# A fused attention and mixture-of-experts kernel: values stationary in four column tiles, probabilities normalised ahead of their transposes

## The diff under test

The value product swaps its operands: the values of one group, 128 by 32, are the weights, in one of four column tiles of the array, and the transposed probabilities stream through, so that the result already has features on partitions. The probabilities are therefore normalised before their transposes: VectorE sums them (`prob_sum`) and takes the reciprocals, GpSimd multiplies (`norm_probs`). ON, its transposes and the stage `o` go; both halves of the value product run together, their bank is split into OT_hi and OT_lo in the same step and then takes the output projection. ScalarE's copy of the values goes: they are loaded straight into VB, and X, the context and the values are loaded pair by pair. The weights are prepared in two steps instead of three.

```diff
-            return dict(ln=i + 2, nxt=i + 1, s=i, v=i - 1, o=i - 2, m=i - 3, u=i - 4, d=i - 5)
+            return dict(ld=i + 4, ln=i + 2, nxt=i + 1, s=i, v=i - 1, m=i - 2, u=i - 3, d=i - 4)
 ...
+            def load_values(p):
+                if not isinstance(p, int) or p > 0:
+                    sp.wait_ge(pv_done, 2 * p)
 ...
                 for n in range(2):
+                    for b in range(2):
+                        sp.dma_start(VB[64 * n:64 * n + 64, b, :, n, :],
+                                     ctx_keys[:, bass.ds(2 * p + b, 1), :]
+                                     .rearrange("k b (g d) -> k (b g) d", g=NG)).then_inc(v_in, 16)
 ...
+                if ld is not None:
+                    if not isinstance(ld, int) or ld > EARLY:
+                        sp.wait_ge(x_in, 16 * (ld - EARLY))
+                        sp.wait_ge(ctx_in_, 16 * (ld - EARLY))
+                    sp.dma_start(X[:, bass.ds(ld, 1), :], x_rows[:, bass.ds(ld, 1), :]).then_inc(x_in, 16)
+                    sp.dma_start(CTX[:, bass.ds(ld, 1), :], ctx_rows[:, bass.ds(ld, 1), :]).then_inc(ctx_in_, 16)
+                if v is not None and s is not None:
+                    load_values(s)
 # TensorE
-                pe.wait_ge(probs, 2 * p + b + 1)
+                pe.wait_ge(pn_ready, 2 * p + b + 1)
 ...
-                    m = pe.transpose(tb[:, g * P:(g + 1) * P], PR[:, b, g * P:(g + 1) * P], ident[:, :])
+                    m = pe.transpose(tb[:, g * P:(g + 1) * P], PN[:, b, g * P:(g + 1) * P], ident[:, :])
 ...
-                    m = pe.matmul(PV[:, (NG * b + g) * w:(NG * b + g + 1) * w], PT[:, b, g * P:(g + 1) * P],
-                                  VB[:, NG * b + g, :, :].rearrange("p h d -> p (h d)"), start=True, stop=True)
+                    m = pe.matmul(PV[32 * g:32 * g + 32, b * P:(b + 1) * P], VB[:, b, g, :, :].rearrange("p h d -> p (h d)"),
+                                  PT[:, b, g * P:(g + 1) * P], start=True, stop=True)
 ...
-                    for b in range(2):
-                        mm = pe.transpose(T[0][:, b * P:(b + 1) * P], ON[:, b, :], ident[:, :])
-                    mm.then_inc(o_t, 1)
 ...
                     values(v, 0)
+                    values(v, 1)
 ...
                     up_piece(u, 2)
-                if v is not None:
-                    values(v, 1)
+                if d is not None:
+                    down_half(d, 1)
 ...
-                    acc = SB[0][:, 0:D]
+                    acc = PV[:, 0:D]
 ...
-                if d is not None:
-                    down_half(d, 1)
 # ScalarE
+                if v is not None:
+                    act.wait_ge(pv_done, 2 * v + 2)
+                    act.activation(OT_hi[:, :, :, :].rearrange("p a b t -> p b a t"),
+                                   PV[:, 0:2 * P].rearrange("p (b a t) -> p b a t", b=2, a=2), ACT.Copy).then_inc(ot_hi, 1)
                 if nxt is not None:
                     q_evac(nxt)
 ...
-                    v_copy(s)
 # VectorE
+            def prob_sum(p, b):
 ...
+                dve.tensor_reduce(pden[:, b, :], PR[:, b, :].rearrange("p (h k) -> p h k", k=KEYS), AX.X,
+                                  ALU.add).then_inc(pden_ready, 1)
+            def prob_rec(p, b):
+                dve.wait_ge(pden_ready, 2 * p + b + 1)
+                dve.reciprocal(prec[:, b, :], pden[:, b, :]).then_inc(prec_ready, 1)
 ...
-                    dve.tensor_tensor(ON[:, :, :].rearrange("p b (h d) -> p (b h) d", d=HD), pv[:, :, 0:HD],
-                                      rec[:, :].unsqueeze(2).to_broadcast([P, 2 * NG * 2, HD]), ALU.mult).then_inc(on_ready, 1)
 # GpSimd
+            def norm_probs(p, b):
+                pool.wait_ge(prec_ready, 2 * p + b + 1)
 ...
+                pool.tensor_tensor(PN[:, b, :].rearrange("p (h k) -> p h k", k=KEYS), PR[:, b, :].rearrange("p (h k) -> p h k", k=KEYS),
+                                   prec[:, b, :].unsqueeze(2).to_broadcast([P, 8, KEYS]), ALU.mult).then_inc(pn_ready, 1)
 ...
                 if ln is not None:
                     rsqrt(ln, ag1, var1_ready, rs1, rs1_ready)
+                if s is not None:
+                    norm_probs(s, 0)
                 if u is not None:
                     weigh(u, 0)
+                if s is not None:
+                    norm_probs(s, 1)
```

More of the change, by code:

```diff
@@ L47, in xattn_moe_kernel @@
     assert S == 64 and KEYS == 64 and D == 256 and HD == 16 and NH == 16 and B == 2 * PAIRS and E == 32
-    EARLY, MID = 4, 6
-    assert PAIRS > 6
+    EARLY = 4
+    assert PAIRS > 12
     x_rows = x.rearrange("(p b) s d -> (b s) p d", b=2)
@@ L68, in xattn_moe_kernel @@
         CTX = sb("CTX", [P, PAIRS, DK])
-        V2 = sb("V2", [P, B, DK])
         WU_hi = sb("WU_hi", [P, KC, UW], F32R)
@@ L104, in xattn_moe_kernel @@
         PT = sb("PT", [P, 2, 512])
-        VB = sb("VB", [P, 2 * NG, 2, VW])
-        rec = sb("rec", [P, 2 * NG * 2])
-        ON = sb("ON", [P, 2, P])
+        PN = sb("PN", [P, 2, 512])
+        VB = sb("VB", [P, 2, NG, 2, HD])
+        pden = sb("pden", [P, 2, 8])
+        prec = sb("prec", [P, 2, 8])
         OT_hi = sb("OT_hi", [P, 2, 2, S], F32R)
@@ L140, in xattn_moe_kernel @@
         ctx_early = sem("ctx_early")
[L141 to L146, removed]
+        x_in = sem("x_in")
+        ctx_in_ = sem("ctx_in_")
+        v_in = sem("v_in")
         bias_in = sem("bias_in")
@@ L156, in xattn_moe_kernel @@
         identr_ready = sem("identr_ready")
-        consts_zero = sem("consts_zero")
+        vb_zero = sem("vb_zero")
         consts_ready = sem("consts_ready")
@@ L168, in xattn_moe_kernel @@
         pv_done = sem("pv_done")
-        o_t = sem("o_t")
         wc_done = sem("wc_done")
@@ L182, in xattn_moe_kernel @@
         sub_ready = sem("sub_ready")
-        rec_ready = sem("rec_ready")
-        on_ready = sem("on_ready")
+        pden_ready = sem("pden_ready")
+        prec_ready = sem("prec_ready")
         ot_lo = sem("ot_lo")
@@ L223, in xattn_moe_kernel @@
         cs_ready = sem("cs_ready")
-        vb_ready = sem("vb_ready")
+        pn_ready = sem("pn_ready")
         aw_ready = sem("aw_ready")
@@ L255, in stages @@
         def stages(i):
-            return dict(ln=i + 2, nxt=i + 1, s=i, v=i - 1, o=i - 2, m=i - 3, u=i - 4, d=i - 5)
-        FILL = 6
-        LAST = PAIRS + 5
+            return dict(ld=i + 4, ln=i + 2, nxt=i + 1, s=i, v=i - 1, m=i - 2, u=i - 3, d=i - 4)
+        FILL = 5
+        LAST = PAIRS + 4
         PREP = [[range(0), range(0), range(0, 2)]]
-        for i in range(1, 4):
-            a = 6 * i - 4
-            PREP.append([range(a, a + 2), range(a + 2, a + 4), range(a + 4, a + 6)])
+        for i in range(1, 3):
+            a = 8 * i - 6
+            PREP.append([range(a, a + 3), range(a + 3, a + 6), range(a + 6, a + 8)])
         NONE = [range(0)] * 3
@@ L277, in schedule @@
                 at(i)
-            with eng.Fori(0, PAIRS - 2 - FILL) as t:
+            with eng.Fori(0, PAIRS - 4 - FILL) as t:
                 step(**stages(t + FILL), prep=NONE)
-            for i in range(PAIRS - 2, LAST):
+            for i in range(PAIRS - 4, LAST):
                 at(i)
@@ L284, in first, with streamed @@
             return isinstance(p, int) and p == at
+        def streamed(p):
+            return p is not None and (not isinstance(p, int) or p >= EARLY)
         @block.sync
@@ L290, in load @@
                 sp.dma_start(t[:, a:b, :], rows[:, a:b, :]).then_inc(arrived, 16)
-            def load_values(a, b, arrived):
+            def load_values(p):
+                if not isinstance(p, int) or p > 0:
+                    sp.wait_ge(pv_done, 2 * p)
+                else:
+                    sp.wait_ge(vb_zero, 1)
                 for n in range(2):
-                    sp.dma_start(V2[64 * n:64 * n + 64, 2 * a:2 * b, :], ctx_keys[:, 2 * a:2 * b, :]).then_inc(arrived, 16)
+                    for b in range(2):
+                        sp.dma_start(VB[64 * n:64 * n + 64, b, :, n, :],
+                                     ctx_keys[:, bass.ds(2 * p + b, 1), :]
+                                     .rearrange("k b (g d) -> k (b g) d", g=NG)).then_inc(v_in, 16)
             load(X, x_rows, 0, EARLY, x_early)
@@ L310, in _ @@
                              .rearrange("a (h i) k -> (a i) h k", h=2)).then_inc(gu_in, 16)
-            load(X, x_rows, EARLY, MID, x_mid)
-            load(CTX, ctx_rows, EARLY, MID, ctx_mid)
             for g in range(G):
@@ L315, in _, with step @@
                              .rearrange("a (c o) i -> (a o) c i", c=KC)).then_inc(dn_in, 16)
[L316 to L320, removed]
+            load_values(0)
+            def step(ld, ln, nxt, s, v, m, u, d, prep):
+                if ld is not None:
[6 more added lines that the diff above has]
+                    load_values(s)
                 if d is not None:
@@ L366, in values @@
                 if b == 0:
-                    pe.wait_ge(vb_ready, 2 * p + 2)
```

(86 more changed lines are left out.)

4 lines of the change are left out of this document (removed).

## The computation

```python
# x: 64 x 64 x 256, ctx: 64 x 64 x 64; 16 heads of 16 in 4 groups; 32 experts, 8 merged groups, inner size 96
def xattn(q, k, v, Wc, bc):
    qh = q.reshape(b, s, 4, 4, 16).transpose(0, 2, 3, 1, 4)
    kh = k.reshape(b, s, 4, 16).transpose(0, 2, 1, 3)       # v likewise
    probs = softmax(einsum('bghsd,bgtd->bghst', qh, kh) / 4)
    out = einsum('bghst,bgtd->bghsd', probs, vh)
    return out.transpose(0, 3, 1, 2, 4).reshape(b, s, 256) @ Wc.T + bc

def ffn(x):                                                  # x: tokens x 256
    probs = softmax(x @ gate_weight.T)
    top_val, top_idx = top_k(probs, 8); top_val /= top_val.sum(-1)
    w_tg = top_val @ one_hot(merge_groups[top_idx], 8)
    gate, up = split(einsum('th,goh->tgo', x, gate_up_proj[dominant_experts]))
    y = einsum('tgi,ghi->tgh', silu(gate) * up, down_proj[dominant_experts])
    return einsum('tg,tgh->th', w_tg, y)

x = x + xattn(layernorm(x), ctx, ctx, Wc, bc)
x = x + ffn(layernorm(x))
```

## Baseline

| | |
|---|---|
| time, median of 3 runs (lowest to highest) | 440.15 us (439.56 to 440.71) |
| the profiled execution, its own time | 441.17 us |
| its span | 439.4 us |
| PE, matmuls | 413.3 us, 94% |
| PE, weight loads | 406.0 us, 92% |
| DVE (VectorE) | 343.2 us, 78% |
| ACT (ScalarE) | 293.9 us, 67% |
| POOL (GpSimd) | 198.9 us, 45% |
| the same up-projection matmul in two following steps | 249.69 us and 262.10 us: 12.41 us a step |

### Its profile

One profiled execution on the slowest core, in us unless ns is written; L12 is line 12 of the kernel. 1 busy time (PEld: TensorE's weight loads), 2 busy tenths in 40 slices (PEclk: granted clock), 3 DMA queues, 4 the chain that ended last, 5 costly groups with the idle time before them and its releaser, 6 DMA issues.

```text
span 439.4 us, 11088 instructions
## 1 busy us (share of the span) xinstructions
PE 413.3 (94%) x3122; PEld 406.0 (92%) x3122; DVE 343.2 (78%) x1179; ACT 293.9 (67%) x850; POOL 198.9 (45%) x299
## 2 busy tenths in 40 slices
PE   0598799999999999999999999999999999999995
PEld 0497789999999999999999999999999999999995
DVE  3658888788988888888878887888888888786772
ACT  1668777776677667776677677766776677754441
POOL 3410364545455554445455544444455545333533
PEclk9859999999999999999999999999999999999998
DMA  5699700000000000000000000000000000000000
GB/s 124 160 204 281 160 1 14 2 12 12 12 12 12 12 12 12 0 12 12 12 12 12 12 12 12 0 12 12 12 12 12 12 12 8 6 13 13 24 13 25
DMA packets 27457, 14.52 MB, mean 33 GB/s; under 512 B 17554, under 2 KB 27442, under 8 KB 27442
## 3 DMA queue, kind: packets, MB, share of 16 engines
q1 hardware_dynamic: 27298, 14.21, 13.6%
q10 hardware_dynamic: 144, 0.13, 0.1%
HBM read 10.14 MB, written 4.19 MB: 33 GB/s over the span
## 4 chain that ended last, share of the span: by engine, by line
PE 87%; SPq 3%; DVE 3%; ACT 2%; issue 2%; DMA 1%; POOL 1%; POOLq 0%; DVEq 0%
PE PV L371 11%; PE U L385 11%; PE U L387 10%; PE U L386 10%; PE SB L353 7%; PE T L361 6%; PE SB L403 5%; PE SB L404 5%; PE SB L405 5%; PE T L396 5%; PE T L336 2%; PE SB L512 2%; PE SB L510 2%; PE SB L511 2%; PE T L498 2%
## 5 line engine op out<-in xcount | busy, mean ns | idle before, releaser
L856 POOL TENSOR_TENSOR GW<-GT,WG 128x384 f32<-128x384 f32 x64 | 53.0, 828 | 105.3 <-DVE WG L781 75.1
L385 PE MATMUL U<-WU_hi,X_hi 128*128 128x384 f32 (+1 forms) x256 | 94.7, 370 | 0.0
L828 POOL TENSOR_TENSOR rs<-ag,half 128x1 f32<-128x1 f32 x64 | 35.3, 551 | 115.4 <-DVE ag L646 115.3
L387 PE MATMUL U<-WU_hi,X_lo 128*128 128x384 f32 (+1 forms) x256 | 87.2, 341 | 0.0
L386 PE MATMUL U<-WU_lo,X_hi 128*128 128x384 f32 (+1 forms) x256 | 87.0, 340 | 0.0
L860 POOL TENSOR_TENSOR AW<-AU,GW 128x384 f32<-128x384 f32 x64 | 64.6, 1009 | 8.6 <-DVE AU L680 2.2
L564 ACT ACTIVATE GT<-U 128x192 f32<-128x192 f32 x128 | 42.0, 328 | 36.3 <-PE U L387 36.3
L371 PEld LDWEIGHTS PV<-VB,PT 128*128 128x128 f32 x512 | 65.7, 196 | 0.0
L556 ACT ACTIVATE PR<-SM 128x512 f32<-128x512 f32 x64 | 40.7, 637 | 35.6 <-DVE SM L672 35.6
L371 PE MATMUL PV<-VB,PT 128*128 128x34 f32 x512 | 64.3, 271 | 0.0
L550 ACT ACTIVATE KT<-T 32x256 fp32r<-32x256 f32 x128 | 48.2, 376 | 14.3 <-PE T L343 13.2
(11 more groups left out here) (85 smaller groups left out, 996.3 us busy)
## 6 DMA issues: line engine op xcount, KB each, us to landing
out<-X SPq DMA_DIRECT2D x32, 128.0 KB, 1.7
X<-in_x SPq DMA_DIRECT2D x1, 3328.0 KB, 19.4
V<-in_ctx SPq DMA_DIRECT2D x2, 896.0 KB, 11.0
GU_raw<-in_L_ffn_gate_up_proj SPq DMA_DIRECT2D x8, 192.0 KB, 3.6
CTX<-in_ctx SPq DMA_DIRECT2D x1, 832.0 KB, 17.3
DN_raw<-in_L_ffn_down_proj SPq DMA_DIRECT2D x8, 96.0 KB, 4.1
X<-in_x SPq DMA_DIRECT2D x1, 512.0 KB, 6.3
WC_raw<-in_L_xattn_Wc SPq DMA_DIRECT2D x4, 64.0 KB, 4.5
```

Source lines behind the costliest of these rows:

```text
L385: pe.matmul(o, X2_hi[:, k, :], WU_hi[:, k, cols], start=(k == 0), stop=False)
L387: m = pe.matmul(o, X2_lo[:, k, :], WU_hi[:, k, cols], start=False, stop=(k == KC - 1))
L856: pool.tensor_tensor(GW[:, cols].rearrange("p (g i) -> p g i", i=I), GT[:, cols].rearrange("p (g i) -> p g i", i=I), WG[:, n * h:(n + 1) * ...
```

## On the chip

New time over old: 1.0041, so close to no change.

The changed kernel takes 441.24 us (median of 14 runs, 440.39 to 443.31) against 439.73 us (14 runs, 439.17 to 440.73) for the kernel before. The ratio worked out from all these runs is 1.0041, with a 95% interval of 1.0026 to 1.0055: slower by 0.4% (the two medians by themselves lie 0.3% apart).

What follows compares the result with a forecast made beforehand. TensorE's own work was taken as the bound, with VectorE taking over; 32 steps times 0.3 to 0.4 us (11 us), plus 3 us for fill and drain, less 4 us for loads and waits, gave 430 us, range 416 to 446.

Steps and rivals of the forecast that it cites:

- TensorE would need 11.1 to 11.3 us a step: TensorE, steady step of 12.4 us: value products fall from 1.63 to 0.5 to 0.7 us, ON's two transposes (0.2 us) go.
- VectorE would take over as the bound: Steady step: VectorE, close behind TensorE at 10.2 us, becomes the bound; TensorE's 1.2 us are mostly not collected.
- VectorE would be busy for 11.1 us, and a step come to 11.9 to 12.1: VectorE: two sums of 0.66 us and small reciprocals, less a 0.42 us multiply, add 0.9 us; small gaps complete the step.
- That only TensorE and VectorE bound the step: Steady step: TensorE's own work bounds it before the change, VectorE after; no other bound was named.
- GpSimd has room: GpSimd: two products over 512 elements, 1.3 us each, raise it from 6.0 to 8.7 us a step, still with room.
- Value loads in small pieces have time: Value loads: they become many small pieces, with a whole step to arrive.
- One stage less would give 3 us, loads and tighter waits cost 4: Whole kernel: one shorter stage in fill and drain gains perhaps 3 us; loads and tighter waits cost 4 us.
- Slower if the column tiles ran one after another and chains grew: Value products stay near 1.7 us, longer VectorE and GpSimd chains delay transposes: 12.6 us a step, 446 us; slower 0.23.

## Review

### Why the prediction was wrong

The prediction was 430 us, faster by 2%; measured were 441.24 us against 439.73, slower by 0.4%. The main cause of the missing gain: TensorE's work fell by 1.2 us a step, but two other bounds stood at almost the length of the old step. One is VectorE's queue, 11.5 us of work, 0.6 us of waiting for a tanh and 0.3 us of small gaps; the other is a closed chain through the down projection and the keys, which the new order on TensorE had lengthened. A step takes 12.40 us instead of 12.41. With ScalarE's tanh alone moved ahead of the exponentials the kernel took 437.7 us, with the transposes of the keys alone moved ahead of the second half of the down projection 442.4, with both 422.7: each bound hid the other.

- **TensorE would need 11.1 to 11.3 us a step.** Right. With sums, reciprocals and multiplies left out and the keys' transposes moved ahead, the step was 11.16 us and TensorE 99% busy. The value products fell from 1.63 to 0.57 us, within the 0.5 to 0.7 forecast. The two transposes of ON were put at 0.2 us; the distance between starts in the trace of before is 0.13 (250.64 to 250.77 us). The Trainium skill, "TensorEngine Tiling (Array Packing)", section "Key Properties", says that different tiles can load and multiply in parallel; the 0.57 us for sixteen instructions of 128 columns agree.
- **VectorE would take over as the bound.** Right in kind. Its queue holds the step of the changed kernel: it is 48% of the chain that ended last; issuing the value products twice, 0.44 us a step, lengthened it by 0.09 us, and moving the keys ahead alone left it at 12.41.
- **VectorE would be busy for 11.1 us, and a step come to 11.9 to 12.1.** This step failed. It was busy for 11.5 us (278.84 of 300 us, times the step of 12.40), and with 0.6 us of waiting for the tanh and 0.3 us of small gaps that is 12.40. By the distance between starts the two sums (0.60 us each) and reciprocals (0.11 each) less the multiply into ON and its reciprocal (0.42 and 0.29) come to 0.7 us more, less than the 0.9 forecast. Put at nothing was what GpSimd does to VectorE's old instructions. The selection went from 185 to 573 ns beside one of the new products, and XS, the low part of the normed input, from 426 to 644 ns beside GW, an old product that it now meets: together 0.6 us a step (0.40 and 0.23 by the distance between starts). 10.2, 0.7 and 0.6 are the 11.5 us measured. The 0.4 us by which 11.1 fell short are as much as the 0.3 to 0.4 us a step that the sum had counted on. That they alone would have given the gain isn't shown: with the selection moved away from GpSimd's product it took 183 ns again, the next instruction was stretched in its place, from 402 to 676 ns, and of the 0.25 us of VectorE's time that this freed the step gave 0.06.
- **That only TensorE and VectorE bound the step.** This failed too, unseen. The change put the second half of the down projection, 1.2 us of TensorE, ahead of the transposes of the keys. Behind these come ScalarE's four KT copies (1.54 us), XS, the norm's statistics, the scores' maxima and subtraction, the tanh and AT_lo, the low part of the gated product, on which that half waits. With the normalisation left out this chain was closed and held the step at 11.86 us; with the keys' transposes put back ahead the step was 11.16. With the normalisation in, the second bound takes in more: with only the tanh moved it closed over two steps in 24.45 us, and with only the sums and reciprocals left out in 24.02 us, from GpSimd's second multiply through TensorE's queue with both halves of the down projection, the keys, the scores, the tanh and the router back to GpSimd. That is why leaving out sums and reciprocals (1.4 us of VectorE's queue) gave only 0.38 us a step, 428.3 us in all.
- **GpSimd has room.** Right for its load: 8.1 us a step against 8.7 forecast, as the products over 512 elements took 1.04 us each and not 1.3. TensorE's wait for the second of them (0.45 us a step) wasn't what held the changed kernel: without the second multiply it was gone, and the kernel still took 437.9 us. But GpSimd is a link of the second bound, and how much a shorter product would give there no run shows.
- **Value loads in small pieces have time.** Right: each landed in 2.1 us (median) and was issued some 9 us before its product; the profile shows no wait of the value products for a transfer in the steady loop.
- **One stage less would give 3 us, loads and tighter waits cost 4.** Neither shows: the first pair was finished 3.4 us earlier, and the last eight took 2.9 us longer, 0.5 us gained in all against 1 us lost in the sum. What made the last pairs slower wasn't tried.
- **Slower if the column tiles ran one after another and chains grew.** The tiles ran side by side; the side was right by the longer chains alone, and far from the 446 us.

What stays open: the 0.4% itself. The changed kernel's profiled execution was the fastest of 14, and its span is no longer than that of before; where its other runs, up to 443.3 us, lose time no trace here shows. How much of the 22% of the chain listed as "issue" is start-up of VectorE's short instructions wasn't tried either.

### What to carry to other kernels

When one engine is full and work moves off it to others, one of them already busy for 82% of the time, add up the closed chains through the step as well as each queue, with the new order of the instructions: a bound 0.2 us below the one that is relieved takes all but 0.2 us of the gain. Follow such a chain over more than one step: here it closed only after two. If one relief shows nothing in the time, that doesn't clear its cause; try it together with the next candidate, since only the pair shows a tie. And when work goes to GpSimd, look which VectorE instructions that read two operands from SBUF will now run beside it, and price them as longer; a new place in the order can bring them beside an old GpSimd instruction too.

### What the runs showed of the hardware

Sixteen matmul instructions in four column tiles (128 by 32 weights, 128 columns of f32 streamed) took 0.57 us with entry and exit. With the group issued twice it took 1.01 us: sixteen more cost 0.44 us, 28 ns each, which leaves about 0.13 us for entry and exit together. In the full-width form sixteen with 34 columns took 1.63 us, 102 ns each. Around the tiled group the weight loads idle for 0.17 us on entry and 0.20 us on exit:

```profile
250.16 0.38 PEld L381 LDWEIGHTS PV<-PT,VB 128*32 128x32 f32 x16 [0.17 <-issue]
...
250.74 0.39 PEld L346 LDWEIGHTS T<-ident_r,XS 128*128 128x128 f32 x4 [0.20 <-issue]
```

The Trainium skill, "TensorEngine Tiling (Array Packing)", section "Key Properties", says that changing the tiling mode drains TensorE; the gaps at both borders agree with it. They are idle time of the weight loads, partly covered by matmuls that still run, so they are more than the 0.13 us that the group pays.

Some VectorE instructions were stretched while a GpSimd product ran: with two operands read from SBUF the 128x32 selection from 185 to 573 ns and the 128x256 XS from 426 to 644 ns, and a 128x256 tensor_scalar, xn, from 402 to 676 ns. Others weren't. The norm's statistics, which read one operand from SBUF, took 0.42 us at 258.38 us, beside PN from 258.36 us on, as before the change. Instructions with one of their two operands in PSUM kept their length too: AU, at 258.12 us beside AW, took 0.34 us, and 338 ns on average against 347 before.
